# Tokens kept as even and odd halves, and one scratch copy of queries and keys for both uses

## Chip, core and metric

The kernel runs on one core of one Trainium2 chip. The metric is the device time of one launch in microseconds. The kernel before takes 4006.42 us, the median of 3 runs (4005.93 to 4008.66). Its arithmetic is FP32 throughout; where an operand is split in a rounded high part and a low rest (`fp32r`), several matmuls together give the precision of one in FP32.

## What is computed

`x` has 4 batches of 2048 tokens of 256 values (8192 tokens). After a layer norm, two blocks read the same rows and are added to `x`:

```
xn  = layernorm(x)
out = x + attention(xn) + ffn(xn)

# attention, 16 heads of 16:
q, k, v = xn@Wq.T+bq, xn@Wk.T+bk, xn@Wv.T+bv
q_hel, k_hel = einsum('bshd,hed->bshe', q or k, Whel) + bhel      # 64 per head, as 32 pairs
qn, kn = each pair scaled to length 1
qn = scramble(qn)     # (b,h,p,s,2) -> swap the last two axes -> reshape to (b,h,p,s,2)
kn = scramble(kn)
score = 0.5 * (q.k / 4) + 0.5 * (sum over pairs of qn.kn) / 32
out   = softmax(score) @ v, then @ Wo.T + bo

# ffn: one shared expert and 8 routed ones, hidden width 128, best 2 by sqrt(softplus(logit))
```

What matters for the change is `scramble`. The swap and the reshape put, for a pair p, the first components of all 2048 tokens ahead of the second components, and then cut this row of 4096 into pairs again. So row s of the scrambled array holds one component of tokens 2s and 2s+1 (modulo 2048): the first component for the rows below 1024, the second for those above. The helical part of a score row therefore needs its tokens as evens and odds. Softmax and the sum over keys don't depend on the order of the keys, and the order of the queries is only the order of the output's rows.

## The kernel before

The program has three stages in sequence: `tokens`, `attention`, `project`. (A second attention stage, for inputs whose scores are out of range, is behind a flag and isn't entered.)

**tokens** works on 16 tiles of 512 tokens (four to a batch; t is the tile, j its place in the batch). TensorE's order in a tile, written out by hand: two projections of queries (m = 0, 1; the keys are m = 2, 3), values and router logits for four groups of 128 tokens (line 368 with 264 columns), the two projections of keys, then the second layer of the expert network of tile t-1 with the transposition of this tile's gate (line 375) ahead of its last quarter, then the nine hidden layers of this tile (line 368 again) with the transposition of the next tile's x in between. A first tile has no second layer to do. ScalarE rounds queries and keys (`round_qk`, line 282), copies the pairs (`pairs_of`, line 287), loads its table for Silu (line 325), copies the turned gate (`copy_gate_t`, line 293), runs the Silus (line 299) and roundings (line 306) of the hidden layers, and loads the table for the next tile's exponentials (line 311). VectorE makes the low parts (`low_qk`, line 489), takes values and logits (lines 497, 499), computes the router's gate, normalises the next tile, weighs the hidden activations with the gate (`weigh_hid`, line 519) and makes their low parts (line 523).

The gate takes a way through DRAM. SyncE stores the turned gate (8 x 512) to `GS` (line 196), waits for it to land, and loads it back as `gate_b`, broadcast to 128 partitions (line 199, two loads of 1 MB). All DMAs of this stage are issued by SyncE in one order: load x of tile t+2; in the first batch a part of `hel_w` (line 150), which waits until the preceding tile's weights are stored; eight stores of the high and low parts of queries and keys to `QS` and `KS` (line 187), the values to `VS` after four of them; the gate's store and its loads; the sixteen stores of the pairs to `QE` and `KE` (line 207); in the first batch four stores of weights to `WS` (line 156); `PART` of the tile before (line 146).

The pairs are the even and the odd tokens of queries and keys, high and low: eight activations of 128x512 a tile, which read with a step of two and write `pairs`, from which 16 DMAs of 128 KB store them. So every query and key is stored twice, in token order (QS, KS) and as evens and odds (QE, KE).

**attention** runs over 64 heads, two buffers, software-pipelined. For each head TensorE computes 32 blocks of scores of 128 keys by 1024 queries (line 874, four matmuls each) and weighs the values with them (line 886). Between the scores of head n it does the preparation of later heads. Eight helical matmuls (`helical`, line 901) make 128 rows of 512 tokens each from `src`, which was loaded from QE and KE (lines 722 and 724, evens and odds in two blocks of partitions). The four of the key side belong to head n+1 and stand in the first half of head n; the four of the query side belong to n+2 and stand in the second half. All use the one PSUM bank `ps_h`, and each waits until VectorE has copied the one before (`take`, line 985). VectorE scales them to unit length in several passes and splits them in high and low; SyncE places these with 12 DMAs from SBUF to SBUF as rows of the operands (`place`, line 752), and then two rows of shifts (line 760). The rows of the plain scores come from QS and KS (`load_rows`, line 742). ScalarE does the exponentials (line 826).

**project** divides by the sums, multiplies with Wo and adds `PART` (which holds x and the expert network's result), in 16 tiles. For each, SyncE loads four blocks of 256 KB (`heads`, `scale`) and `part` of 512 KB (lines 1194 to 1197), and ScalarE's queue stores `out`, 512 KB (line 1203).

Of the kernel before, what the change touches and what calls it, by code (L numbers as in the profile page):

```python
# [7 lines left out]
F32 = mybir.dt.float32  # L8
F32R = mybir.dt.float32r
ALU = mybir.AluOpType  # L10
ACT = mybir.ActivationFunctionType
# [3 lines left out]
D = E // H  # L15
HX = 64
# [32 lines left out]
def tokens(nc, a):  # L49

    with ExitStack() as ctx:
# [18 lines left out]
        pairs = sb("pairs", [P, 2, 4, 2, TOK // 2])  # L70
        pairs_hi, pairs_lo = pairs[:, 0], pairs[:, 1]
# [25 lines left out]
        w_raw = pairs[:, :, :, :, :].rearrange("p r m o t -> p (r m o t)")[:, 0:EC * WCOLS].rearrange("p (c n) -> p c n", c=EC)  # L97
# [23 lines left out]
        qk_out, pairs_hi_ready, pairs_lo_ready, pairs_out = (  # L121
            sem("qk_out"), sem("pairs_hi_ready"), sem("pairs_lo_ready"), sem("pairs_out"))
# [10 lines left out]
        QK_OUT, PAIRS_OUT = 8 * 16, 16 * 16  # L133
        T = B * TILES

        with nc.Block() as block:

            @block.sync
            def _(sp):
                def load_x(t, j):  # L140

                    sp.dma_start(x[:, j], a["x"][bass.ds(t * TOK, TOK), :].rearrange("(s p) e -> p s e", p=P)).then_inc(x_in[j], 16)

                def store_y(t):
                    sp.wait_ge(y_ready, 2 * t + 2)
                    sp.dma_start(a["PART"][bass.ds(t * TOK, TOK), :].rearrange("(s p) e -> p s e", p=P), y[:, :, :]).then_inc(y_out, 16)
# [27 lines left out]
                def batch(b, first, last):  # L174
                    for j in range(TILES):
# [25 lines left out]
                        for part, (tile, ready) in enumerate(((pairs_hi, pairs_hi_ready), (pairs_lo, pairs_lo_ready))):  # L201
                            sp.wait_ge(ready, t + 1)
                            for m in range(4):
                                dst = a["QE"] if m < 2 else a["KE"]
                                rows = dst[bass.ds(b * H + (m % 2) * 8, 8)]
# [15 lines left out]
                sp.wait_ge(pairs_out, T * PAIRS_OUT)  # L221
# [37 lines left out]
            def _(act):  # L259
# [17 lines left out]
                def round_qk(t, m):  # L277
                    act.wait_ge(qk_ready, t * 4 + m + 1)
                    if m == 0:
                        wait(act, qk_out, t * QK_OUT)  # L280
                        wait(act, pairs_hi_ready, t)
                    act.activation(qk_hi[:, m, :], ps_qk[m], ACT.Identity, bias=a["bqk_sb"][:, m:m + 1]).then_inc(qk_hi_ready, 1)

                def pairs_of(t, tile, of, ready, done):
                    act.wait_ge(ready, t * 4 + 4)
                    for m in range(4):
                        last_copy = act.activation(tile[:, m], of[:, m, :].bitcast(F32).rearrange("p (t o) -> p o t", o=2), ACT.Copy)
                    last_copy.then_inc(done, 1)
# [19 lines left out]
                def batch(b, first, last):  # L308
                    for j in range(TILES):
# [10 lines left out]
                        wait(act, pairs_out, t * PAIRS_OUT)  # L320
                        if first and j == 0:
                            act.wait_ge(w_lo_ready, 2)
                        pairs_of(t, pairs_hi, qk_hi, qk_hi_ready, pairs_hi_ready)
                        pairs_of(t, pairs_lo, qk_lo, qk_lo_ready, pairs_lo_ready)
# [137 lines left out]
            def _(dve):  # L462
# [22 lines left out]
                def low_qk(t, m):  # L485
                    dve.wait_ge(qk_hi_ready, t * 4 + m + 1)
                    if m == 0:
                        wait(dve, pairs_lo_ready, t)
# [155 lines left out]
def attention(nc, a, every_key):  # L644

    run = "again_" if every_key else ""
    with ExitStack() as ctx:
# [63 lines left out]
        ROWS_IN, SRC_IN, PLACES = 4 * 16, 4 * 16, 6 * 16  # L711

# [606 lines left out]
```

## Time and profile before

| | |
|---|---|
| median of the runs | 4006.42 us |
| profiled execution | 4006.81 us, its span 4005.0 us |
| granted TensorE clock, mean | 0.974 of full speed |
| TensorE busy | 3796.5 us (95%) |
| ScalarE busy | 2651.5 us (66%) |
| VectorE busy | 2545.9 us (64%) |
| DMA moved | 508.35 MB in 263959 packets |

The span reaches from the first to the last instruction. A busy TensorE isn't a TensorE at its peak, as its matmuls are pipelined. A duration is that of one instruction; in brackets behind it stands how long its engine was idle before it, and what ended that. In the rows, PE is TensorE, PEld its weight loads, ACT ScalarE, DVE VectorE, POOL GpSimd, and SPq SyncE's queue: for its DMAs the duration is that of the issue, not of the transfer. The stages of the execution are roughly: tokens to 690 us, attention to 3845 us, project to the end.

### The profile page before, as it was taken

To read this page: it belongs to the slowest core of one execution; us is meant where nothing else is said; L and a number is where in the kernel's file an instruction comes from. 1 tells how busy PE (TensorE), PEld (TensorE's weight loads), DVE (VectorE), ACT (ScalarE), POOL (GpSimd) and SP (SyncE) were. 2 spreads that over 40 slices of the span, in tenths; PEclk is the share of its full clock that TensorE was granted. 3 is DMA by queue.
4 is the path that set the end of the run, shared out by engine and by line. 5 is a ranking of instruction groups with operands and counts; after the bars stand their busy time and mean duration, and the time that the engine had idled before them with its cause. 6 is when DMAs were issued, how large, how long until landed. Compare 5 with 4: busy or idle time off the path is not lost. (4 is left out here: it accounts for less than half of the span.)

```text
span 4005.0 us, 62953 instructions
## 1 busy us (share of the span) xinstructions
PE 3796.5 (95%) x21986; PEld 2727.0 (68%) x21986; DVE 2545.9 (64%) x3449; ACT 2651.5 (66%) x2918; POOL 110.1 (3%) x61
## 2 busy tenths in 40 slices
PE   7899998599999999999999999999999999999956
PEld 6888887366666666666666666666666666666634
DVE  6666665666666666666666666666666666666513
ACT  5555554477777777777777777777777777777720
POOL 1111211000000000000000000000000000000000
PEclk9999999799999999999999999999999999999978
DMA  6766664455444554444544554445444454455337
GB/s 208 235 205 198 192 197 153 103 111 111 109 104 109 112 112 105 104 104 108 113 108 107 110 112 105 109 108 113 108 104 104 106 113 110 105 111 111 85 106 247
DMA packets 263959, 508.35 MB, mean 127 GB/s; under 512 B 68884, under 2 KB 157746, under 8 KB 253498
## 3 DMA queue, kind: packets, MB, share of 16 engines
q1 hardware_dynamic: 255418, 498.79, 50.7%
q10 hardware_dynamic: 8448, 8.39, 0.6%
q8 instruction: 50, 0.82, 0.1%
q14 instruction: 43, 0.35, 0.0%
HBM read 188.40 MB, written 116.26 MB: 76 GB/s over the span
## 5 line engine op out<-in xcount | busy, mean ns | idle before, releaser
L826 ACT ACTIVATE sb_probs<-ps_attention 128x1024 f32<-128x1024 f32 x2048 | 1970.0, 1028 | 799.4 <-PE ps_attention L874 729.8
L874 PE MATMUL ps_attention<-sb_qa,sb_ka 128*128 128x512 f32 x4096 | 1302.7, 399 | 4.6 <-DMA sb_qb<-sb_shift_lo 4.6
L874 PE MATMUL ps_attention<-sb_qb,sb_kb 114*128 114x512 f32 x4096 | 1289.3, 396 | 0.0
L874 PEld LDWEIGHTS ps_attention<-sb_qa,sb_ka 128*128 128x128 f32 x4096 | 767.0, 190 | 280.6 <-issue 111.5
L886 PE MATMUL ps_attention<-sb_probs,sb_v_ones 128*32 128x512 f32 x8192 | 916.2, 593 | 0.0
L874 PEld LDWEIGHTS ps_attention<-sb_qb,sb_kb 114*128 114x128 f32 x4096 | 776.2, 189 | 180.9
L886 PEld LDWEIGHTS ps_attention<-sb_probs,sb_v_ones 128*32 128x32 f32 x8192 | 355.0, 110 | 450.6 <-issue 271.8
L1077 DVE COPY sb_o_sb<-ps_attention 128x512 f32<-128x512 f32 x64 | 44.3, 691 | 443.2 <-PE ps_attention L886 443.2
L985 DVE COPY sb_q_own<-ps_attention 128x512 f32<-128x512 f32 x128 | 88.0, 687 | 249.7 <-PE ps_attention L901 249.7
L368 PE MATMUL ps_tokens<-sb_xt_hi,sb_w_hi 128*128 128x512 f32 x416 | 173.6, 417 | 13.4 <-ACT sb_hid L299 8.4
L299 ACT ACTIVATE sb_hid<-ps_tokens,sb_b_sb 128x512 f32<-128x512 f32 x144 | 99.1, 688 | 117.5 <-PE ps_tokens L368 107.8
L368 PE MATMUL ps_tokens<-sb_xt_hi,sb_w_lo 128*128 128x512 f32 x416 | 170.3, 409 | 0.0
L368 PE MATMUL ps_tokens<-sb_xt_lo,sb_w_hi 128*128 128x512 f32 x416 | 169.3, 407 | 0.0
L1037 DVE TENSOR_REDUCE sb_row_max<-ps_attention 128x8 f32<-128x1024 f32 x128 | 150.8, 1220 | 22.2 <-PE ps_attention L919 22.2
L393 PE MATMUL ps_tokens<-sb_w_hi,sb_hid_hi 128*128 128x256 f32 x576 | 163.6, 284 | 0.0
L397 PE MATMUL ps_tokens<-sb_w_hi,sb_hid_lo 128*128 128x256 f32 x576 | 162.7, 282 | 0.8 <-DVE sb_hid_lo L523 0.8
L394 PE MATMUL ps_tokens<-sb_w_lo,sb_hid_hi 128*128 128x256 f32 x576 | 162.6, 282 | 0.0
L1216 PE MATMUL ps_project<-sb_wo,sb_normed 128*128 128x256 f32 x256 | 79.6, 480 | 77.0 <-DVE sb_normed L1231 77.0
L901 PE MATMUL ps_attention<-sb_q_src,sb_hel_w 98*128 98x512 f32 x256 | 104.6, 408 | 41.3 <-DMA sb_q_src<-QE 16.0
L985 DVE COPY sb_q_mate<-ps_attention 128x512 f32<-128x512 f32 x128 | 88.5, 691 | 85.6 <-PE ps_attention L901 85.6
L919 PEld LDWEIGHTS ps_attention<-sb_kb,sb_qb 48*128 48x128 f32 x1024 | 120.5, 190 | 23.5 <-issue 23.5
L1049 DVE TENSOR_SCALAR sb_shift_hi<-ps_attention 16x128 fp32r<-16x128 f32 x64 | 17.8, 279 | 185.1 <-PE ps_attention L927 185.1
(132 smaller groups left out, 4280.4 us busy)
## 6 DMA issues: line engine op xcount, KB each, us to landing
sb_ka<-sb_k_high SPq DMA_DIRECT2D x256, 256.0 KB, 4.4
sb_gate_b<-GS SPq DMA_DIRECT2D x32, 1024.0 KB, 6.3
sb_qa<-sb_q_high SPq DMA_DIRECT2D x128, 256.0 KB, 3.5
sb_qa<-sb_q_low SPq DMA_DIRECT2D x128, 256.0 KB, 4.7
sb_qb<-sb_q_high SPq DMA_DIRECT2D x128, 256.0 KB, 5.4
sb_kb<-sb_k_low SPq DMA_DIRECT2D x128, 256.0 KB, 5.5
QE<-sb_pairs SPq DMA_DIRECT2D x128, 128.0 KB
KE<-sb_pairs SPq DMA_DIRECT2D x128, 128.0 KB
```

The lines of the kernel that those rows point to most:

```text
L299: act.activation(hid[:, (j * NX + e) % RING, :], ps_a[:, e % 2, :], ACT.Silu, bias=a["b1_sb"][:, e:e + 1]).then_inc(silu_done, 1)
L368: mm = pe.matmul(out, lhs[l](c), rhs[r](c), start=(k == 0), stop=(k == len(terms) - 1))
L393: pe.matmul(out, hid_hi[:, e, s * P:(s + 1) * P], w2_hi[:, e, :], start=False, stop=False)
L394: pe.matmul(out, hid_hi[:, e, s * P:(s + 1) * P], w2_lo[:, e, :], start=False, stop=False)
L397: mm = pe.matmul(out, hid_lo[:, e, s * P:(s + 1) * P], w2_hi[:, e, :], start=False, stop=(e == NX - 1))
L826: act.activation(probs[:, tb % GROUP, half * HALF:(half + 1) * HALF], ps_s[:, BUF[k], :], ACT.Exp, scale=0.125).then_inc(exp_done, 1)
L874: mm = pe.matmul(ps_s[:, BUF[k], c * 512:(c + 1) * 512], rows[K][s][0:depth, tb * P:(tb + 1) * P], rows[Q][s][0:depth, at:at + 512], start ...
L886: mm = pe.matmul(ps_o[32 * c:32 * c + 32, :], v_ones[:, s, tb, :], probs[:, tb % GROUP, c * 512:(c + 1) * 512], start=(tb == 0), stop=(tb ...
L901: pe.matmul(ps_h, hel_w[:, mine, :], src[w][:, chunk * 512:(chunk + 1) * 512], start=True, stop=True).then_inc(hel_ready, 1)
L919: mm = pe.matmul(ps_s[:, SPARE[part], r * P:(r + 1) * P], q[:, blk * P:(blk + 1) * P], sample, start=True, stop=True)
L985: dve.tensor_copy(dst[:, chunk * 512:(chunk + 1) * 512], ps_h).then_inc(hel_out, 1)
L1037: dve.tensor_reduce(row_max[:, 0, part * half:(part + 1) * half], ps_s[:, SPARE[part], :].rearrange("p (r t) -> p r t", r=half), AX.X, ALU ...
```

## The change

The order of tokens within a batch changes: all evens come first, then all odds.

- **tokens.** A tile still is 512 consecutive tokens, but x is loaded so that the first two groups of 128 are its even tokens and the last two its odd ones. Queries and keys thus come out of the projections as 256 evens and 256 odds, and each store to QS or KS writes two runs of 256 tokens for each row, one in either half. `pairs`, its activations, its 16 DMAs a tile, QE and KE and their semaphores go. The weights' raw tile, which had shared the memory of `pairs`, has a tile of its own. PART is stored back in natural order.
- **attention.** `load_src` reads evens and odds from the halves of QS and KS, by four DMAs as before. The copy of the helical matmul's result reads PSUM with a step of two, so that each half of a tile holds the even and the odd score rows; `place` writes them as pieces of 512 tokens, twice as many as before. Value blocks are picked by a table, `V_SLOT`.
- **project.** A tile of 512 in the new order is 512 evens or odds of a batch, so `part` is loaded and `out` stored in rows of 1 KB that lie 2 KB apart.

```diff
-        pairs = sb("pairs", [P, 2, 4, 2, TOK // 2])
-        w_raw = pairs[...]
+        w_raw = sb("w_raw", [P, EC, WCOLS])
...
+                def token_rows(of, t):
+                    return of[bass.ds(t * TOK, TOK), :].rearrange("(g p q) e -> p q g e", g=2, q=2)
...
-                    sp.dma_start(x[:, j], a["x"][bass.ds(t * TOK, TOK), :].rearrange("(s p) e -> p s e", p=P))
+                    sp.dma_start(x[:, j].rearrange("p (q g) e -> p q g e", q=2), token_rows(a["x"], t))
...
-                                sp.dma_start(rows[:, part, :, j * TOK:(j + 1) * TOK],
-                                             src[:, m, :].bitcast(F32)).then_inc(qk_out, 16)
+                                sp.dma_start(rows[:, part].rearrange("h d (q t) -> h d q t", q=2)[:, :, :, j * TOK // 2:(j + 1) * TOK // 2],
+                                             src[:, m, :].bitcast(F32).rearrange("p (q t) -> p q t", q=2)).then_inc(qk_out, 16)
...
-                        for part, (tile, ready) in enumerate(((pairs_hi, pairs_hi_ready), (pairs_lo, pairs_lo_ready))):
-                            sp.wait_ge(ready, t + 1)
-                            for m in range(4):
...
-                                for parity in range(2):
-                                    sp.dma_start(rows[:, parity, part, :, j * TOK // 2:(j + 1) * TOK // 2],
-                                                 tile[:, m, parity, :]).then_inc(pairs_out, 16)
...
-                        pairs_of(t, pairs_hi, qk_hi, qk_hi_ready, pairs_hi_ready)
-                        pairs_of(t, pairs_lo, qk_lo, qk_lo_ready, pairs_lo_ready)
...
-                    part = (a["QE"], a["KE"])[w][bass.ds(n, 1)]
+                    rows = (a["QS"], a["KS"])[w][bass.ds(n, 1)]
...
-                            sp.dma_start(dst[:, c * HALF:(c + 1) * HALF].bitcast(F32),
-                                         tile[c * HX:(c + 1) * HX, :].bitcast(F32)).then_inc(placed, 16)
+                            sp.dma_start(dst.bitcast(F32).rearrange("p (q c i) -> p q c i", q=2, c=2)[:, :, c, :],
+                                         tile[c * HX:(c + 1) * HX, :].bitcast(F32).rearrange("p (q i) -> p q i", q=2)).then_inc(placed, 16)
...
-                    dve.tensor_copy(dst[:, chunk * 512:(chunk + 1) * 512], ps_h).then_inc(hel_out, 1)
+                    dve.tensor_copy(dst[:, :].rearrange("p (q i) -> p q i", q=2)[:, :, chunk * 256:(chunk + 1) * 256],
+                                    ps_h.rearrange("p (i q) -> p q i", q=2)).then_inc(hel_out, 1)
...
+                return of[b * S:(b + 1) * S, :].rearrange("(t q) e -> q t e", q=2)[j // 2, at:at + TOK, :].rearrange("(s p) e -> p s e", p=P)
```

## Rows read from the trace of the kernel before

**Rows 1.** Windows of tokens, attention, project: length, busy us by engine, clock, DMA share, GB/s.

```profile
60.00:640.00 580.00, 536.47 (x3233) 478.82 (x3232) 372.20 (x895) 320.12 (x504) 93.46 (x42) 0.96 0.65 204
...
720.00:3880.00 3160.00, 3098.22 (x18053) 2117.98 (x18053) 2060.60 (x2362) 2278.37 (x2335) 0.00 (x0) 0.99 0.48 107
3880.00:4005.00 125.00, 76.43 (x250) 58.96 (x248) 37.74 (x47) 0.00 (x0) 0.00 (x0) 0.83 0.72 248
```

**Rows 2.** Table of waits of TensorE: total us, times, longest.

```profile
PE ps_tokens L368 <- DVE sb_logit L499: 43.1, 15, 5.5
```

**Rows 3.** Time line of ScalarE (first mark of tile 1); windows between the marks.

```profile
77.08 0.59 ACT L293 ACTIVATE sb_gate_t<-ps_tokens 8x512 f32<-8x512 f32 x1 [4.34 <-PE ps_tokens L375]
...
77.08:100.60 23.52, 21.09 (x113) 17.59 (x111) 13.73 (x23) 12.70 (x21) 0.00 (x0) 1.00 0.61 198
121.56:143.44 21.88, 20.78 (x113) 17.66 (x111) 13.90 (x24) 12.71 (x20) 0.00 (x0) 1.00 0.62 203
165.10:185.56 20.46, 20.46 (x112) 17.52 (x111) 13.21 (x22) 12.71 (x21) 0.00 (x0) 1.00 0.62 209
206.39:229.01 22.62, 21.02 (x112) 17.51 (x111) 11.85 (x18) 12.71 (x21) 0.00 (x0) 1.00 0.58 192
250.65:270.50 19.85, 19.85 (x107) 16.91 (x107) 12.33 (x18) 12.60 (x21) 0.00 (x0) 1.00 0.67 219
```

**Rows 4.** Time line of SyncE's queue, tiles 1, 2 and 6; one row of VectorE.

```profile
80.09 1.36 SPq L196 DMA_DIRECT2D GS<-sb_gate_t  x1
85.51 0.82 SPq L199 DMA_DIRECT2D sb_gate_b<-GS  x2
...
90.44 1.90 DVE L519 TENSOR_TENSOR sb_hid<-sb_hid,sb_gate_b 128x512 f32<-128x512 f32 x3 [6.65 <-DMA sb_gate_b<-GS]
...
111.46 0.62 SPq L187 DMA_DIRECT2D QS<-sb_qk_hi  x1
...
284.22 1.17 SPq L187 DMA_DIRECT2D KS<-sb_qk_lo  x1
290.64 0.31 SPq L196 DMA_DIRECT2D GS<-sb_gate_t  x1
292.13 0.83 SPq L199 DMA_DIRECT2D sb_gate_b<-GS  x2
```

**Rows 5.** Groups of 60 to 640 us, shapes apart: count, busy us, mean ns, idle before.

```profile
L306 ACT ACTIVATE sb_hid_hi<-sb_hid 128x512 fp32r<-128x512 f32 x126 | 73.2, 622 | 3.6 <-DVE sb_hid L519 3.2
...
L287 ACT ACTIVATE sb_pairs<-sb_qk_hi 128x512 f32<-128x512 f32 x56 | 33.4, 668 | 1.3
```

**Rows 6.** Time line of tile 0, ScalarE, TensorE and VectorE.

```profile
26.69 2.33 ACT L287 ACTIVATE sb_pairs<-sb_qk_hi 128x512 f32<-128x512 f32 x4
...
33.33 0.75 PE L368 MATMUL ps_tokens<-sb_xt_hi,sb_w_hi 128*128 128x512 f32 x1 [4.16 <-ACT sb_hid L299]
...
35.65 0.40 DVE L611 SCALAR_TENSOR_TENSOR sb_gate<-sb_rank,sb_active 128x32 f32<-128x32 f32 x3
...
40.26 0.59 ACT L293 ACTIVATE sb_gate_t<-ps_tokens 8x512 f32<-8x512 f32 x1 [0.20 <-PE ps_tokens L375]
...
47.22 1.90 DVE L519 TENSOR_TENSOR sb_hid<-sb_hid,sb_gate_b 128x512 f32<-128x512 f32 x3 [4.29 <-DMA sb_gate_b<-GS]
```

**Rows 7.** Lines 207 and 187 by themselves: duration ns min/median/max, first and last start.

```profile
L207 SPq DMA_DIRECT2D QE<-sb_pairs x128: 598/612/1884, 43.2 to 666.1; - x128
...
L187 SPq DMA_DIRECT2D QS<-sb_qk_hi x32: 598/616/2401, 17.8 to 636.9; - x32
```

**Rows 8.** Time line of VectorE and TensorE, query side in mid-attention.

```profile
2040.30 1.22 DVE L1018 SCALAR_TENSOR_TENSOR sb_k_own<-sb_k_own,sb_k_work 128x1024 f32<-128x1024 f32 x1
2041.79 0.69 DVE L985 COPY sb_q_mate<-ps_attention 128x512 f32<-128x512 f32 x1 [0.28 <-PE ps_attention L901]
...
2044.26 0.68 DVE L985 COPY sb_q_own<-ps_attention 128x512 f32<-128x512 f32 x1
...
2045.56 0.40 PE L901 MATMUL ps_attention<-sb_q_src,sb_hel_w 98*128 98x512 f32 x1
```

More of the change, by code:

```diff
@@ L120, in tokens @@
         ln_step, stats_ready, rank_ready = sem("ln_step"), sem("stats_ready"), sem("rank_ready")
-        qk_out, pairs_hi_ready, pairs_lo_ready, pairs_out = (
-            sem("qk_out"), sem("pairs_hi_ready"), sem("pairs_lo_ready"), sem("pairs_out"))
+        qk_out = sem("qk_out")
         gate_out, gate_in = sem("gate_out"), [sem("gate_in0"), sem("gate_in1")]
@@ L132, in tokens @@
         LATE_LOWS = 3
-        QK_OUT, PAIRS_OUT = 8 * 16, 16 * 16
+        QK_OUT = 8 * 16
         T = B * TILES
@@ L280, in round_qk @@
                         wait(act, qk_out, t * QK_OUT)
-                        wait(act, pairs_hi_ready, t)
                     act.activation(qk_hi[:, m, :], ps_qk[m], ACT.Identity, bias=a["bqk_sb"][:, m:m + 1]).then_inc(qk_hi_ready, 1)
[L284 to L288, printed above, removed]
                 def copy_gate_t(t):
@@ L319, in batch @@
                         round_qk(t, 3)
-                        wait(act, pairs_out, t * PAIRS_OUT)
-                        if first and j == 0:
-                            act.wait_ge(w_lo_ready, 2)
-                        pairs_of(t, pairs_hi, qk_hi, qk_hi_ready, pairs_hi_ready)
-                        pairs_of(t, pairs_lo, qk_lo, qk_lo_ready, pairs_lo_ready)
                         act.preload_act_table_set(SILU_SET)
@@ L486, in low_qk @@
                     dve.wait_ge(qk_hi_ready, t * 4 + m + 1)
-                    if m == 0:
-                        wait(dve, pairs_lo_ready, t)
                     dve.scalar_tensor_tensor(out=qk_lo[:, m, :], in0=ps_qk[m], scalar=a["bqk_sb"][:, m:m + 1],
@@ L711, in attention @@
         ROWS_IN, SRC_IN, PLACES = 4 * 16, 4 * 16, 6 * 16
+        V_SLOT = [tb % 8 // 2 * SUB + tb // 8 * 2 + tb % 2 for tb in range(TB)]
         with nc.Block() as block:
@@ L717, in load_src @@
                 def load_src(n, w):
-                    part = (a["QE"], a["KE"])[w][bass.ds(n, 1)]
+                    rows = (a["QS"], a["KS"])[w][bass.ds(n, 1)]
                     for parity in range(2):
-                        r = 3 * D * parity
+                        r, at = 3 * D * parity, parity * HALF
                         sp.dma_start(src[w][r:r + 2 * D, :].bitcast(F32),
-                                     part[:, parity].rearrange("o a d t -> (o a d) t")).then_inc(src_in[w], 16)
+                                     rows.rearrange("o a d t -> (o a d) t")[:, at:at + HALF]).then_inc(src_in[w], 16)
                         sp.dma_start(src[w][r + 2 * D:r + 3 * D, :].bitcast(F32),
-                                     part[:, parity, 0].rearrange("o d t -> (o d) t")).then_inc(src_in[w], 16)
+                                     rows[:, 0].rearrange("o d t -> (o d) t")[:, at:at + HALF]).then_inc(src_in[w], 16)
                 def load_hel_w(n):
@@ L885, in weigh @@
                         for c in range(4):
-                            mm = pe.matmul(ps_o[32 * c:32 * c + 32, :], v_ones[:, s, tb, :], probs[:, tb % GROUP, c * 512:(c + 1) * 512],
+                            mm = pe.matmul(ps_o[32 * c:32 * c + 32, :], v_ones[:, s, V_SLOT[tb], :], probs[:, tb % GROUP, c * 512:(c + 1) * 512],
                                            start=(tb == 0), stop=(tb == TB - 1), tile_position=(0, 32 * c))
@@ L1196, in _ @@
                                      a["RS"][h:h + 8, j:j + 1, :].broadcast_to([8, D, 512])).then_inc(heads_in[slot], 16)
-                    sp.dma_start(part[:, slot], a["PART"][t * TOK:(t + 1) * TOK, :].rearrange("(s p) e -> p s e", p=P)).then_inc(part_in[slot], 16)
+                    sp.dma_start(part[:, slot], token_rows(a["PART"], b, j)).then_inc(part_in[slot], 16)
             @block.scalar
@@ L1202, in _ @@
                     act.wait_ge(out_ready, (t + 1) * 2)
-                    act.dma_start(a["out"][t * TOK:(t + 1) * TOK, :].rearrange("(s p) e -> p s e", p=P), out[:, t % 2]).then_inc(out_stored[t % 2], 16)
+                    act.dma_start(token_rows(a["out"], t // TILES, t % TILES), out[:, t % 2]).then_inc(out_stored[t % 2], 16)
                 for j in range(2):
```

13 lines of the change are left out of this document (5 added, 8 removed).

## The prediction

> **What bounds the kernel now.** I read the windows by stage first [rows 1]: what each engine is busy there, and the granted clock. TensorE leads in every window, so a microsecond is won only where it stands still or runs slowly. In the 3160 us of attention TensorE is busy 3098, and ScalarE and VectorE have some 30% to spare; nothing that only relieves them moves it. In the 580 us of the tokens stage TensorE is busy 536, which leaves 44 idle, and the DMA share is 0.65. The last 125 us (projection) are DMA-bound: share 0.72, TensorE 76 us busy. The table of waits gives the tokens stage's idle time a name [rows 2]: 43.1 us before the value and router matmuls (line 368), waiting for VectorE's evacuation of the logits, 15 times, longest 5.5 us. That mean of 2.9 us a tile hides two populations, which the third view separates.
>
> The third view is the time line of ScalarE by tile, cut into windows at two marks [rows 3]: the copy of the turned gate (line 293; the row of tile 1 stands there), and the table load that opens the next tile (line 311). Between them lie the hidden layer, the gate's way through DRAM and back, and the weighting. From one to the other:
> tile 1: 77.08 to 100.60 = 23.5 us; tile 2: 121.56 to 143.44 = 21.9; tile 3: 165.10 to 185.56 = 20.5; tile 4: 206.39 to 229.01 = 22.6; tile 5: 250.65 to 270.50 = 19.85. In tile 5 TensorE is busy through the whole window, so its 19.85 is the yardstick (tile 3's window is full too, so its 0.6 us more may not be to be had). Tiles 1 to 4 lose (23.52 + 21.88 + 20.46 + 22.62) - 4 x 19.85 = 9.1 us.
>
> The time line of SyncE's queue says why [rows 4]. In tile 1 the gate was in SBUF at 77.08 + 0.59 = 77.7, but its store to GS was issued at 80.09 and the broadcast load behind it only at 85.51, 5.4 us later, for the store had to land behind what was queued. In tile 6 the store goes out at 290.64, at once, and the load at 292.13, 1.5 us later. VectorE then stood 6.65 us for gate_b in tile 1. What made SyncE late is what it did before: in the preceding tile the sixteen stores of the pairs, which are in line ahead of the weight stores WS, and a load of `hel` that waits for these. The pattern repeats: behind tile 1's gate loads come pairs, WS, PART, x and `hel`, and tile 2's first QS store goes out at 111.46, though its rows were ready at about 102.6 (the mark at 100.60, 1.28 us of table load, 0.69 of rounding). From tile 5 on there are no WS stores, SyncE catches up, and the pairs cost nothing.
>
> **The change, part by part.** The result is measured against the profiled execution's 4006.81 us (span 4005.0, 1.8 around it); the median of the runs, 4006.42, lies 0.4 lower.
>
> *Pairs copies on ScalarE go* (128 activations, 8 a tile, 0.67 us each by [rows 5]). In tiles 1 to 15 they lie under TensorE's second layer: behind them ScalarE still waits 4.34 us for the turned gate [rows 3]. So 5.4 us a tile of ScalarE time is worth 0 and makes this wait 9.7. The wait `pairs_lo_ready` of VectorE and `pairs_hi_ready` of ScalarE go too; both had been met half a tile earlier. Worth 0.
>
> Tile 0 is different, having no second layer to hide anything [rows 6]. The copies start at 26.69 and take 4.6 us, the table load for Silu stands behind them, and TensorE stands 4.16 us for the first Silu. Without them the Silu starts about 27.9, and the 4.16 us disappear. They are not won whole: what is late next is the gate. TensorE may turn it when VectorE has it, at 35.65 + 0.40 = 36.05; eight small matmuls take some 1.1 us, so the gate's copy starts at about 37.2 instead of 40.26. The gate's landing, for which VectorE waits 4.29 us until 47.22, moves by the same 3.1 us, and behind it VectorE works without a break to the tile's end. Tile 0: -3.1. If the transposes (which need VectorE's normalised rows) came to bound instead, it would be less, at worst 1; if the landing too became quicker without the pairs' traffic behind it, 4.3.
>
> *256 pairs stores go from SyncE's queue* (16 a tile, 0.61 us each unblocked, 10 us a tile, and some 14 where the queue is full). In tiles 0 to 3 the WS stores follow the gate loads at once, SyncE has those 10 to 14 us back against the 8.9 us by which it was late in tile 2 (111.46 against 102.6), and the GS store goes out when the gate is there. Tiles 1 to 4 then run at the 19.85 of tile 5: -9.1. Lower bound 0 (the WS stores alone keep the queue late), upper bound 12, if the shorter stalls at the tile's end also save stretches at the lower clock behind them. From tile 5 on: 0, as TensorE paces these tiles.
>
> *QS and KS stores in two runs per row*, so 1 KB pieces for 2 KB. A QE store of 128 KB in 1 KB pieces issues in 0.61 us and a QS store of 256 KB in 2 KB pieces in 0.62, the medians of [rows 7], so piece size alone costs no issue time. The upper bound is a store in a full queue, the 1.17 us of tile 6's last KS store [rows 4]: then eight stores cost 4.4 us more a tile, 2.2 of them behind the VS store. That store's issue ends at 284.22 + 1.17 = 285.4 and GS is issued at 290.64, so 5.2 us of cover stand over 2.2. Taken as 0. *x, PART and out with the new token order* keep their 1 KB rows and counts: 0 in the tokens stage, where x is loaded two tiles ahead. In the projection, `part` and `out` are half of each tile's 2 MB (512 KB each, beside four loads of 256 KB), and DMA sets the pace [rows 1]; rows at twice the spacing could cost something or nothing, and I bound it by -1 and +5 and take 0, because both piece and byte counts stay.
>
> *src from QS and KS*: four DMAs as before, rows of 4 KB, only further apart in DRAM. The next head but one waits for them: 0. *Placement in 2 KB pieces*: same bytes, same twelve DMAs. The key rows are issued in mid-head and the shift rows behind them, and TensorE did not wait for either after the first head. In the prologue of attention the placements are on the path: +0.5, bounds 0 and 2.
>
> *The helical evacuation reads PSUM at a step of two* (line 985, 512 copies of 128x512). The trace has no such read by VectorE. What is nearest: these very copies unstrided, 0.690 us; and ScalarE's stride-two reads of SBUF in the pairs copies, 0.668, against its plain reads of the same size, 0.622 [rows 5], so +0.05. I take +0 to +0.05 for the copy. Bounds: 0 and twice the elements' time. The cover is in [rows 8]: the last helical matmul of the group, at 2045.56, needs the copy begun at 2044.26, which ends at 44.95, 0.61 before. Three lengthened copies precede it, with 0.28 us of idle time among them, so nothing is lost until the copy grows by (0.61 + 0.28) / 3 = 0.30 us. At +0.05: 0.
> The Trainium skill speaks against this edit. Advanced Engine Details and Errata, section PSUM Cachelines, has 8-byte lines and wants every two consecutive elements contiguous for best throughput; a step of two FP32 values takes one element from each line. By that rule this is the second rival below; by the plain-copy row it is 0. No row here shows it either way.
>
> Sum: 4006.8 - 3.1 - 9.1 + 0.5 = 3995.1, and 0.4 less for the median: 3995.
>
> **The rivals.**
> *A: the queue stays late.* The WS stores (four in each of tiles 0 to 3) and the VS store are the backlog, and twice as many pieces in the QS and KS stores add to it. For it: in tile 3 the lateness costs only 0.6 us though the pairs are the same, so lateness and loss don't go together simply. Against it: steady tiles have the same VS store and are on time. Then tile 0 gives 2 to 3 and tiles 1 to 4 a quarter, 2.3: about 4002, within 0.2%.
> *B: the evacuation slows and TensorE waits for it.* Place: the four helical matmuls in either half of a head. If a PSUM read at step two takes twice as long per element, the copy grows from 0.69 to about 1.22 us (1.22 is what a 1024-element operation takes in [rows 8]), +0.53. For the q group the last matmul is late by 3 x 0.53 - 0.89 = 0.70 us. The k group has the same matmuls with three like operations between its copies; I give it half, 0.35. That is 1.05 us a head, 66 over 63 heads; twelve copies in the prologue add 6. 3995 + 72 = 4067. It decides from a copy of 0.99 us up. For it: nothing measured here excludes it. Against: the stride-two reads that are measured cost ScalarE 7% [rows 5].
> *C: the projection pays* for rows at twice the spacing, or a DRAM pattern of four dimensions issues more slowly than any row here: +5 to +15, so 4000 to 4010.
>
> **How the numbers follow.** The forecast has 0.61, A 0.20, B 0.12, C 0.07. A measurement of this kernel can tell 0.2% from no change, 8 us, so the border to "same" is at 3998.4. The forecast's own bounds: 4006.4 less 1 to 4.3 (tile 0), less 5 to 12 (tiles 1 to 4), plus 0 to 2: 3990 to 4002, mostly below 3998. Faster: 0.60; same: A and the upper end of the rest, 0.23; slower: B and half of C, 0.17. The range reaches up over A and most of C, and leaves out B and little else: 3986 to 4010.
>
> **What would show it.** Right: ScalarE busy about 85 us less; tile 0's 4.16 us stall gone and its gate copied near 37; the broadcast load issued 1.5 us behind the GS store in tiles 1 to 4 as well, no wait of VectorE for gate_b above 1 us, the marks 19.9 us apart throughout; the waits for the logits down from 43 to some 35 us; attention unchanged to a few us; line 985 at 0.69 to 0.74. Wrong: a copy of line 985 near 1.2 us with TensorE waiting on line 901 (B); a GS store that still lands late (A); a projection longer than 125 us (C). I would be wrong too if the later tiles changed their length, as I have found nothing in them that waits for the pairs.

## The result, and the profile after

The changed kernel takes 3996.66 us (median of 8 runs, 3990.8 to 4002.16), the kernel before in the same batch 4007.59 (8 runs, 4005.93 to 4011.03). The ratio is 0.997, 95% interval 0.996 to 0.9981. Timed a second time in a later batch it took 3994.03 (6 runs, 3990.7 to 3998.1), ratio 0.9967 (0.9955 to 0.9979), the kernel before beside it 4008.96 (10 runs). By the medians of each batch the gain is 10.9 and 14.9 us, some 0.3%. The profiled execution took 3996.81 us, span 3995.0.

The windows by stage, cut at events: columns as in [rows 1]. The first window is the one of [rows 1]. The second goes from the first score matmul to the small matmul that closes attention, the third from there to the end.

```profile
60.00:640.00 580.00, 545.64 (x3320) 487.93 (x3319) 380.36 (x912) 258.02 (x397) 98.90 (x43) 0.96 0.50 153
743.24:3831.26 3088.02, 3085.03 (x18019) 2109.54 (x18020) 2022.53 (x2326) 2274.77 (x2332) 0.00 (x0) 1.00 0.49 106
3831.26:3995.00 163.74, 80.61 (x258) 62.11 (x258) 45.66 (x50) 0.00 (x0) 0.00 (x0) 0.75 0.64 214
```

The same two cuts in the kernel before:

```profile
755.46:3844.05 3088.59, 3085.61 (x18018) 2109.94 (x18018) 2023.45 (x2328) 2275.03 (x2332) 0.00 (x0) 1.00 0.48 106
3844.05:4005.00 160.95, 79.81 (x258) 61.63 (x258) 45.66 (x50) 0.00 (x0) 0.00 (x0) 0.76 0.65 217
```

Attention begins 12.2 us sooner (755.46 against 743.24), lasts as long (3088.6 and 3088.0), and the last stage gives 2.8 us back in this execution. So all that is won is won ahead of attention. In the tokens stage the DMA share fell from 0.65 to 0.50 and ScalarE's busy time from 320 to 258 us.

Where in the tokens stage: the windows between the two marks of [rows 3], tiles 1 to 4, of the changed kernel.

```profile
74.52:94.41 19.89, 19.89 (x108) 16.98 (x106) 14.65 (x24) 12.60 (x20) 0.00 (x0) 1.00 0.82 261
115.01:134.93 19.92, 19.92 (x108) 16.99 (x107) 14.27 (x24) 12.60 (x20) 0.00 (x0) 1.00 0.80 260
155.67:175.56 19.89, 19.89 (x108) 16.98 (x106) 14.11 (x23) 12.61 (x20) 0.00 (x0) 1.00 0.76 240
196.40:216.20 19.80, 19.80 (x107) 16.89 (x106) 12.33 (x18) 12.61 (x20) 0.00 (x0) 1.00 0.47 160
```

They sum to 79.5 us, against 88.5 in [rows 3]: 9.0 us less, and TensorE is busy through each. SyncE's queue in tile 1 (compare [rows 4]):

```profile
75.14 0.29 SPq L197 DMA_DIRECT2D GS<-sb_gate_t  x1
76.60 0.82 SPq L200 DMA_DIRECT2D sb_gate_b<-GS  x2
77.47 4.36 SPq L157 DMA_DIRECT2D WS<-sb_hel  x4
...
96.42 0.65 SPq L188 DMA_DIRECT2D QS<-sb_qk_hi  x1
```

The gate's store goes out as soon as the gate is there (74.52 + 0.59), and the broadcast load follows 1.46 us later instead of 5.4. The next tile's first QS store goes out at 96.42, its rows having been rounded at about 96.4; before, it was 8.9 us late.

The table of waits of the changed kernel (total us, times, longest), its rows for the gate's way and for the logits:

```profile
ACT sb_gate_t L278 <- PE ps_tokens L355: 141.3, 16, 9.3
PE ps_tokens L348 <- DVE sb_logit L477: 34.8, 14, 4.4
DVE sb_hid L497 <- DMA sb_gate_b<-GS: 4.7, 6, 3.4
SPq L200 <- DMA GS<-sb_gate_t: 17.9, 16, 1.2
```

TensorE's wait for the logits is down from 43.1 us [rows 2] to 34.8. This is where the late gate had reached TensorE. Tile 2's first value matmul shows it, in the kernel before:

```profile
103.82 0.59 PE L368 MATMUL ps_tokens<-sb_w_hi,sb_xt_hi 128*128 128x264 f32 x1 [5.50 <-DVE sb_logit L499]
```

and in the changed one:

```profile
97.64 0.39 PE L348 MATMUL ps_tokens<-sb_w_hi,sb_xt_hi 128*128 128x264 f32 x1 [2.33 <-DVE sb_logit L477]
```

VectorE waits for the broadcast gate and weighs the hidden activations late. So ScalarE rounds the last of them late, loads its table late (100.60) and rounds the queries late. VectorE waits for that rounding before it takes the logits, and only then does TensorE stand. After the change 14 waits are left: 4.44 us in tile 1 and 2.33 in each of thirteen later tiles, which becomes important below.

Tile 0 after the change, on ScalarE, TensorE and VectorE (compare [rows 6]):

```profile
26.93 1.28 ACT L305 ACT_TABLE_LOAD   x1
...
35.96 0.40 DVE L589 SCALAR_TENSOR_TENSOR sb_gate<-sb_rank,sb_active 128x32 f32<-128x32 f32 x3
...
36.41 1.57 PE L355 MATMUL ps_tokens<-sb_ident,sb_gate 128*128 128x128 f32 x8 [2.77 <-DVE sb_gate L589]
...
38.02 0.59 ACT L278 ACTIVATE sb_gate_t<-ps_tokens 8x512 f32<-8x512 f32 x1 [3.65 <-PE ps_tokens L355]
...
45.01 1.90 DVE L497 TENSOR_TENSOR sb_hid<-sb_hid,sb_gate_b 128x512 f32<-128x512 f32 x3 [3.35 <-DMA sb_gate_b<-GS]
```

The stall for the first Silu has gone, and TensorE stands 2.77 us for the gate instead. The gate's copy is 2.2 us sooner (40.26 to 38.02), and so is its landing (47.22 to 45.01).

Line 964 of the changed kernel by itself, the copy that now reads PSUM at a step of two (ns, min/median/max):

```profile
L964 DVE COPY sb_q_own<-ps_attention x128: 681/690/693, 695.8 to 3720.3; 128x512 f32<-128x512 f32 x128
L964 DVE COPY sb_q_mate<-ps_attention x128: 690/692/692, 697.4 to 3722.1; 128x512 f32<-128x512 f32 x128
```

### The profile page after: what moved, and what is told of

Same layout as the page of the kernel before. It is cut to its first block and busy times, and to the rows that moved or that the text cites. A ratio compares the mean times of both kernels' runs of the same rounds, so it can differ in the third digit from the quotient of the medians.

```text
span 3995.0 us, 62346 instructions
## 1 busy us (share of the span) xinstructions
PE 3794.3 (95%) x21986; PEld 2725.4 (68%) x21986; DVE 2547.3 (64%) x3449; ACT 2577.4 (65%) x2790; POOL 110.1 (3%) x61
## 5 line engine op out<-in xcount | busy, mean ns | idle before, releaser
L1057 DVE COPY sb_o_sb<-ps_attention 128x512 f32<-128x512 f32 x64 | 44.3, 692 | 443.2 <-PE ps_attention L865 443.2
L964 DVE COPY sb_q_mate<-ps_attention 128x512 f32<-128x512 f32 x128 | 88.5, 692 | 85.7 <-PE ps_attention L880 85.7
L898 PEld LDWEIGHTS ps_attention<-sb_kb,sb_qb 48*128 48x128 f32 x1024 | 120.5, 190 | 23.5 <-issue 23.5
```

The costliest lines, as they stand in the source:

```text
L898: mm = pe.matmul(ps_s[:, SPARE[part], r * P:(r + 1) * P], q[:, blk * P:(blk + 1) * P], sample, start=True, stop=True)
L964: dve.tensor_copy(dst[:, :].rearrange("p (q i) -> p q i", q=2)[:, :, chunk * 256:(chunk + 1) * 256], ps_h.rearrange("p (i q) -> p q i", q= ...
```

## Experiments

The batches had their own runs of the kernel before: 4008.63 us in the first, 4008.18 in the second, 4008.96 in the third. Ratios are to these.

**1. Nothing of the pairs, the old token order.** The kernel before without copies and stores; the helical rows are loaded from the halves of the full rows instead, with the same bytes and number of pieces, so they hold the wrong tokens. Experiments 3 and 4 load them in the same way.

```diff
-                        pairs_of(t, pairs_hi, qk_hi, qk_hi_ready, pairs_hi_ready)
-                        pairs_of(t, pairs_lo, qk_lo, qk_lo_ready, pairs_lo_ready)
...
-                                    sp.dma_start(rows[:, parity, part, :, j * TOK // 2:(j + 1) * TOK // 2],
-                                                 tile[:, m, parity, :]).then_inc(pairs_out, 16)
...
-                    part = (a["QE"], a["KE"])[w][bass.ds(n, 1)]
+                    rows = (a["QS"], a["KS"])[w][bass.ds(n, 1)]
```

> The kernel before without the pairs: neither the 128 ScalarE copies nor the 256 stores, src read from contiguous halves of QS and KS (so helical rows get the wrong tokens), everything else in the old order. My theory (the pairs held SyncE's queue late in tiles 1 to 4 and ScalarE in tile 0; the token order costs 3 to 4 us in the projection): 13 us less than before, so about 3994, and 2 to 3 less than the changed kernel; the projection as before, 161 us from the last attention matmul to the end. Rival (the new token order gives or costs nothing, the 2.8 us in the projection are chance): 11 less, equal to the changed kernel.

Measured: 3992.38 us (3990.12 to 3995.15, 5 runs), ratio 0.9961 (0.9948 to 0.9975). GS at 75.39 in tile 1, the broadcast load at 76.86, the mark windows of tiles 1 and 2 19.89 and 19.93. The removal alone gives the whole gain; everything that the new token order adds (1 KB pieces, strided evacuation, strided rows) costs no more than the few us between this run and the two timings of the changed kernel (3996.7 and 3994.0). Its last stage took 164.6 us, with plain rows, where the theory had expected 161: the length of that stage doesn't follow from the token order, and the whole gain was 16 us, not 13.

**2. Only ScalarE's copies left out.** The stores stay, wait for no copy, and store what the tile held from the start. Two small things are added: GpSimd fills the unused part of the tile with zeros at the start, and the gate's first store waits for its setup.

```diff
-                        wait(act, pairs_out, t * PAIRS_OUT)
...
-                        pairs_of(t, pairs_hi, qk_hi, qk_hi_ready, pairs_hi_ready)
-                        pairs_of(t, pairs_lo, qk_lo, qk_lo_ready, pairs_lo_ready)
```

> The kernel before with only the ScalarE copies of the pairs left out (the 16 stores a tile stay and store what the tile holds, not waiting for anything). Theory: ScalarE counts in tile 0 alone, so its 4.2 us stall goes, the gate's copy moves from 40.3 to about 38, and 2 us are won; tiles 1 to 4 keep 22 to 23.5 us between gate copy and table load. About 4006. Rival (ScalarE's 5.4 us a tile matter in every tile): over 8 us won.

Measured: 4006.68 us (4003.8 to 4009.64, 11 runs), ratio 0.9997 (0.9988 to 1.0006): 1.5 us by the medians, not to be told from nothing. The queue of SyncE in tiles 1 and 2, the wait of VectorE in this kernel, and the mark of tile 5:

```profile
77.62 1.16 SPq L198 DMA_DIRECT2D GS<-sb_gate_t  x1
83.00 0.82 SPq L201 DMA_DIRECT2D sb_gate_b<-GS  x2
...
121.51 1.51 SPq L198 DMA_DIRECT2D GS<-sb_gate_t  x1
```

```profile
DVE sb_hid L513 <- DMA sb_gate_b<-GS: 32.2, 11, 7.7
...
247.61 0.59 ACT L294 ACTIVATE sb_gate_t<-ps_tokens 8x512 f32<-8x512 f32 x1 [9.19 <-PE ps_tokens L371]
```

The mark of tile 1 is 3.0 us sooner (74.08), but the load is still issued 5.4 us behind the store. The mark windows of tiles 1 to 4 sum to 90.1 us (23.2, 23.5, 21.7, 21.8), 1.6 more than before, and the stretches between them to as much less. So the 3.0 us of tile 0 are still there at the mark of tile 5 (247.61 against 250.65), and the queue itself is sooner too: tile 1's GS store goes out at 77.62 against 80.09. From that mark to the one of tile 15 this execution takes 405.7 us and the kernel before 403.5; that difference is no larger than the one between two executions of the changed kernel (404.0, and 401.6 in experiment 7). So the 2 us expected are neither excluded nor shown by the times. Tiles 1 to 4 keep their stall without the copies, and outside tile 0 some 70 us of busy ScalarE time were worth nothing that shows.

**3. Only the stores left out.** The copies stay.

```diff
-                                    sp.dma_start(rows[:, parity, part, :, j * TOK // 2:(j + 1) * TOK // 2],
-                                                 tile[:, m, parity, :]).then_inc(pairs_out, 16)
```

> The kernel before with only the 16 pairs stores a tile left out (ScalarE still copies; src read from contiguous halves of QS and KS, so helical rows get the wrong tokens). Theory: the marks of tiles 1 to 4 go to 19.9 us apart, 9 to 10.5 us won (the 9.1 forecast and a little of tile 0, where the stall for Silu stays); the gate load issues 1.5 us behind the gate store. Rival (the WS and VS stores are the backlog): under 3 us won.

Measured: 3994.2 us (3993.18 to 3995.22, 6 runs), ratio 0.9966 (0.9954 to 0.9978). SyncE's queue in tile 1, and TensorE's wait for the logits:

```profile
77.09 0.29 SPq L196 DMA_DIRECT2D GS<-sb_gate_t  x1
78.56 0.82 SPq L199 DMA_DIRECT2D sb_gate_b<-GS  x2
```

```profile
PE ps_tokens L358 <- DVE sb_logit L489: 32.2, 15, 2.3
```

The mark windows are 19.90, 19.93, 19.93 and 19.81. The stores are the cost, 14 us by themselves, more than the 9 to 10.5 expected. At the mark of tile 5 this kernel is 11.6 us ahead of the kernel before (239.06 against 250.65); the rest comes in tiles 5 to 15 (400.6 us against 403.5 from mark to mark), where executions of one kernel differ by nearly as much (404.0 and 401.6). The copies beside the stores make 1.8 us by the medians (against experiment 1), which can't be told from nothing. In the profiles they show in tile 0: its gate's copy starts at 41.01 with them and at 37.34 without. At the first score the two kernels are 0.3 us apart (740.69 and 740.43).

**4. The stores in number, but an eighth of the bytes.** Sixteen a tile as before, 32 tokens of each row for 256.

```diff
-                                    sp.dma_start(rows[:, parity, part, :, j * TOK // 2:(j + 1) * TOK // 2],
-                                                 tile[:, m, parity, :]).then_inc(pairs_out, 16)
+                                    sp.dma_start(rows[:, parity, part, :, j * TOK // 2:j * TOK // 2 + 32],
+                                                 tile[:, m, parity, 0:32]).then_inc(pairs_out, 16)
```

> The kernel before with the same 16 pairs stores a tile, each with 32 instead of 256 tokens (128 B pieces, an eighth of the bytes); ScalarE still copies; src read from contiguous halves of QS and KS. It asks whether SyncE's issue time (16 x 0.61 us) or the bytes behind it made the queue late. If issue time: SyncE is busy 10 us a tile as before, tiles 1 to 4 still lose half or more of their 9 us, 0 to 5 us won. If bytes: issue stays unblocked at 0.6 and the weights' stores land early, so the loss goes as in the run without stores: 9 us or more won.

Measured: 3995.49 us (3991.99 to 3999.36, 8 runs), ratio 0.9968 (0.9958 to 0.9979). SyncE's queue from tile 1 to tile 2:

```profile
77.07 0.29 SPq L196 DMA_DIRECT2D GS<-sb_gate_t  x1
80.62 0.83 SPq L199 DMA_DIRECT2D sb_gate_b<-GS  x2
81.49 2.54 SPq L207 DMA_DIRECT2D QE<-sb_pairs  x4
...
101.66 0.62 SPq L187 DMA_DIRECT2D QS<-sb_qk_hi  x1
```

Four small stores still take 2.54 us of SyncE, 0.63 each, as long as the large ones take unblocked [rows 7]; all sixteen take 11.3 us in this tile, against 14.1 in the kernel before. SyncE remains some 3 us late with the next tile's QS (101.66; its rows were ready at about 98.3), and tile 1's gate load is issued 3.55 us behind its store (1.83 in tile 2). Yet GS goes out at once and the mark windows are 19.9. So the loss was in the bytes that the queue had to move ahead of the gate, not in the sixteen issues. The later tiles store as many bytes of pairs and lose nothing, so these aren't enough alone; what share the stores of weights have isn't shown, as no run leaves those out.

**5. Plain rows in the projection.** The changed kernel; `PART` is read and `out` written at contiguous rows (the diff shows the first), so rows of the output are exchanged.

```diff
-                    sp.dma_start(part[:, slot], token_rows(a["PART"], b, j)).then_inc(part_in[slot], 16)
+                    sp.dma_start(part[:, slot], a["PART"][t * TOK:(t + 1) * TOK, :].rearrange("(s p) e -> p s e", p=P)).then_inc(part_in[slot], 16)
```

> The changed kernel, but the projection loads part and stores out in blocks of 512 adjacent rows, as before (so rows of the output are exchanged). Theory (rows 2 KB apart cost the projection 3 to 4 us): 3 us less than the changed kernel, about 3993.5, and the projection back to 161 us from the last attention matmul to the end. Rival (the new order costs elsewhere, in the 4 KB or 2 KB pieces of attention, or nothing): equal to the changed kernel, 3996 to 3997.

Measured: 3993.54 us (3990.59 to 3994.82, 5 runs), ratio 0.9961 (0.9947 to 0.9974), last stage 161.1 us.

**6. The helical evacuation unstrided.** The changed kernel with the copy as it was before, so that helical rows land at other tokens.

```diff
-                    dve.tensor_copy(dst[:, :].rearrange("p (q i) -> p q i", q=2)[:, :, chunk * 256:(chunk + 1) * 256],
-                                    ps_h.rearrange("p (i q) -> p q i", q=2)).then_inc(hel_out, 1)
+                    dve.tensor_copy(dst[:, chunk * 512:(chunk + 1) * 512], ps_h).then_inc(hel_out, 1)
```

> The changed kernel with the helical copy reading PSUM in plain order (so helical rows land at other tokens). Theory: the read at a step of two costs VectorE nothing, the copy stays at 0.690 us, the time equal to the changed kernel within 1 us. Rival (it costs where the profile doesn't show it, in PSUM access beside TensorE's writes): 2 to 4 us less.

Measured: 3993.53 us (3992.38 to 3994.85, 5 runs), ratio 0.9964 (0.995 to 0.9977). The line by itself:

```profile
L964 DVE COPY sb_q_own<-ps_attention x128: 681/690/692, 693.9 to 3718.8; 128x512 f32<-128x512 f32 x128
L964 DVE COPY sb_q_mate<-ps_attention x128: 690/692/692, 695.5 to 3720.6; 128x512 f32<-128x512 f32 x128
```

The same 0.690 and 0.692 us as with the step of two.

**7. The changed kernel again.** Experiments 5 and 6 both stood 3.1 us below the changed kernel's first timing, and neither profile had a place for it. So it was timed beside the third batch, unaltered.

> The changed kernel itself, unaltered, beside the next two. What is open: plain rows in the projection (3993.5 us) and the plain evacuation (3993.5 us) each stood 3.1 us below the changed kernel's 3996.7 us, but they were timed in another batch, and the cuts in the profiles (attention and projection) show no difference that would carry it. Theory 1 (neither costs anything, 3 us is the scatter between batches): it comes at 3993 to 3995 us here, ratio to the kernel before 0.9963 to 0.9968. Theory 2 (each of the two costs some 3 us): it comes again at 3996 to 3998 us, ratio 0.9970 or more.

Measured: 3994.03 us. The 3 us were scatter between two timings of one kernel: neither the strided rows nor the strided evacuation costs anything that can be told. Its last stage took this long:

```profile
3827.82:3988.90 161.08, 77.13 (x258) 59.67 (x258) 45.67 (x50) 0.00 (x0) 0.00 (x0) 0.79 0.63 217
```

One kernel, twice profiled, 163.7 and 161.1 us in the same stage; the other kernels lie between 160.8 and 165.2. The 2.8 us that the first profile gave back there are no effect of the change.

**8. Values first, on the changed kernel.** The wait for the logits that was left (34.8 us) is a matter of order: VectorE takes the first low part of queries and keys (0.74 us, and it waits for ScalarE's rounding) before the values and logits whose PSUM TensorE wants back.

```diff
-                        low_qk(t, 0)
                         wait(dve, v_out, t * 16)
                         take_vr(t, j, 0)
+                        take_vr(t, j, 1)
+                        low_qk(t, 0)
+                        take_vr(t, j, 2)
                         low_qk(t, 1)
-                        for s in range(1, SUB):
-                            take_vr(t, j, s)
+                        take_vr(t, j, 3)
```

> The changed kernel with VectorE's order at the start of a tile changed: it takes values and logits of the first two groups before the low part of the queries, which has to wait for ScalarE's table load and rounding. It computes the whole reference. Theory: the 34.8 us that TensorE waits for the logits (14 times 2.3 to 4.4) are VectorE's, stuck behind ScalarE, and not ScalarE's time; they go nearly whole, and with them the stretches at the lower clock behind each (1 to 1.5 us a tile): 33 to 55 us less, 3942 to 3964. Rival (something else is late 1 us behind, the ScalarE rounding or the next bank): under 15 us less.

Measured: 3958.65 us (3956.13 to 3959.68, 4 runs), ratio 0.9876 (0.9861 to 0.9892). That is 38 us below the first timing of the changed kernel and 35 below the second. Two rows of its waits:

```profile
PE ps_tokens L348 <- DVE sb_logit L477: 1.7, 1, 1.7
PE ps_tokens L355 <- DVE sb_gate L590: 20.3, 16, 2.7
```

The wait for the logits is gone, and a new one has come for the gate: TensorE reaches its turning about 1.1 us before VectorE has it.

**9. The same order, on the kernel before.** The edit is that of experiment 8.

> The kernel before with the order of VectorE alone changed: values and logits of token groups 0 and 1 ahead of the first low part of queries and keys. Everything of the change left out. Theory 1 (the logit wait and the late gate copy are two separate losses, 43.1 us and 9 to 12 us): it wins about as much as on the changed kernel (38 us), so 3968 to 3973 us, and the marks of tiles 1 to 4 are still up to 3 us longer than the others. Theory 2 (they overlap: where VectorE takes the logits earlier, ScalarE's copies are met earlier and the gate is held up more): it wins 25 us or less, 3983 us or more.

Measured: 3978.06 us (3976.9 to 3983.92, 5 runs), ratio 0.9927 (0.9914 to 0.9941), between the two theories' times; the profiled execution, 3983.92 us, was the longest of the five. The profile decides for the second in kind: the two losses overlap. The mark windows of tiles 1 to 4 are no longer 88.5 us but 102.2:

```profile
73.68:99.79 26.11, 22.32 (x104) 18.42 (x103) 14.32 (x24) 12.72 (x20) 0.00 (x0) 0.87 0.64 200
117.80:144.00 26.20, 22.35 (x104) 18.35 (x103) 14.34 (x24) 12.72 (x20) 0.00 (x0) 0.87 0.64 201
161.78:186.88 25.10, 22.36 (x112) 18.66 (x111) 14.41 (x25) 12.73 (x20) 0.00 (x0) 0.93 0.66 207
205.61:230.42 24.81, 21.94 (x113) 18.41 (x112) 11.93 (x19) 12.71 (x21) 0.00 (x0) 0.96 0.64 203
```

SyncE's queue in tiles 1 and 2, the store of tile 2 in the kernel before, then VectorE's first weighting in tile 1 from its time line, and its wait for the broadcast gate in the table of waits:

```profile
72.38 5.55 SPq L187 DMA_DIRECT2D KS<-sb_qk_hi  x1
...
80.68 1.27 SPq L196 DMA_DIRECT2D GS<-sb_gate_t  x1
86.08 0.83 SPq L199 DMA_DIRECT2D sb_gate_b<-GS  x2
...
125.09 1.24 SPq L196 DMA_DIRECT2D GS<-sb_gate_t  x1
```

```profile
124.34 1.46 SPq L196 DMA_DIRECT2D GS<-sb_gate_t  x1
```

```profile
90.66 1.90 DVE L519 TENSOR_TENSOR sb_hid<-sb_hid,sb_gate_b 128x512 f32<-128x512 f32 x3 [10.29 <-DMA sb_gate_b<-GS]
```

```profile
DVE sb_hid L519 <- DMA sb_gate_b<-GS: 44.6, 9, 10.4
```

The gate is there at 73.68 + 0.59 = 74.3, 3.4 us sooner than before, but its store goes out at 80.68 against 80.09: the same moment. VectorE's weighting starts at 90.66 against 90.44 [rows 4]. From one GS store to the next it is 44.4 us, as it is 44.3 in the kernel before and 43.9 in experiment 2, though the engines were given different things to do in each. In tiles 1 to 4 of the kernel before, the pace is set by SyncE's queue and not by any engine; whatever an engine gains there, it waits for the queue. It was not ScalarE's copies that took it, as theory 2 had it. At the mark of tile 5 the kernel is only 2.3 us ahead (248.36 against 250.65), at the first score 25.0 (730.43 against 755.46). Seen from the other side, taking the pairs away is worth 0.9927 to 0.9876, about 20 us, once the order is right, where it was 11 to 15.

**10. The gate sooner as well.** Experiment 8, and the third low part (0.65 us) behind the softplus, for TensorE needs it only at its first hidden matmul.

```diff
                         dve.reciprocal(inv[:, :, :], one_ex[:, :, :])
-                        low_qk(t, 2)
...
                         dve.tensor_tensor(softplus[:, :, :], log_soft[:, :, :], soft[:, :, :], ALU.add).then_inc(soft_ready, 1)
+                        low_qk(t, 2)
                         low_qk(t, 3)
```

> The changed kernel with values first, as in the run that gave 3958.7 us, and also the third low part of queries and keys (0.65 us) behind the softplus instead of ahead of it, so that the gate is made 0.65 us sooner. In the run before TensorE waited 20.3 us in 16 turns of the gate for VectorE's gate (about 1.1 us in a tile). Theory 1 (that wait ends on VectorE's chain): the wait falls to some 10 us and the time by 8 to 10, to 3948 to 3951 us. Theory 2 (ScalarE's log or GpSimd's top-two sets the gate instead): no change within 2 us, 3957 to 3961. Slower if TensorE then waits for the third low part at its first hidden matmul: over 3961.

Measured: 3948.59 us (3947.02 to 3951.16, 5 runs), ratio 0.9852 (0.9839 to 0.9866): 10 us less, and 60 less than the kernel before. It is the fastest of all. Two rows of its waits:

```profile
PE ps_tokens L355 <- DVE sb_gate L590: 10.2, 15, 2.0
DVE sb_hid L497 <- DMA sb_gate_b<-GS: 7.9, 11, 2.7
```

The wait for the gate halved, as theory 1 had it: 10.1 us less, some 0.65 in each of 15 tiles.

## Why the prediction was right, and where it was off

The forecast was 3995 us and the sum behind it 3995.1 for the profiled execution; that one took 3996.8, and the medians were 3996.7 and 3994.0. The cause was right, the stores' bytes in one queue, though part of the agreement is luck. Two executions of the changed kernel lie 6 us apart (3996.8 and 3990.7). Tile 0 gave less than its term, the stretches between the marks gave more, and the last stage took 2.8 us that belong to no term. Step by step:

- *Pairs copies worth 0 in tiles 1 to 15*: right. ScalarE's wait for the turned gate grew from 66.6 to 141.3 us, and experiment 2 gave 1.5 us for all copies, those of tile 0 with them. Their size was off: "ScalarE busy about 85 us less" counted 128 times 0.67 us, and it was 74.1 less (2651.5 to 2577.4). Consecutive activations overlap in the profile; the four of [rows 6] take 2.33 us together, and 128 / 4 x 2.33 is 74.6. A busy time goes by that pitch, not by the mean duration of one.
- *Tile 0, -3.1*: the mechanism was right, the term too large. The 4.16 us stall went and the gate became what is late, but the copy started at 38.02 instead of 37.2: VectorE had the gate at 36.36 (not 36.05), and the eight matmuls took 1.57 us, not 1.1. The landing moved by 2.2, the mark of tile 1 by 2.6. Experiment 2 shows the gain by itself, 3.0 us at the mark of tile 5 with the stores still there: it doesn't depend on the second term.
- *The stores leave SyncE's queue, -9.1 in tiles 1 to 4*: right, -9.0 by the windows, and experiments 3 and 4 show the cause, their bytes. The row that decided it was the 1.5 us against 5.4 from the GS store to the load [rows 4]. The forecast had reckoned in issue time, though, 10 to 14 us of SyncE against 8.9 of lateness. Experiment 4 keeps 11.3 of the 14.1 us and loses the stall all the same. A further 2.1 us, which the upper bound had allowed for, came too: the four stretches between the marks (100.60 to 121.56 and the three after it, up to the mark of tile 5) sum to 85.09 us before and 83.01 after, at a granted clock of 0.84, 0.84, 0.92 and 0.84 before and 0.92 in all four after. The third, where the clock was the same, took as long (20.83 and 20.84). From the mark of tile 5 to that of tile 15 0.5 us of the 13.6 was lost again (403.5 us before, 404.0 after). That is scatter: the repeat of the changed kernel took 401.6 us there.
- *The logits' wait down to some 35*: 34.8. Here the forecast stopped short of a question: it saw two populations in the 43.1 us and explained one of them. The other, 2.33 us a tile, was an order on VectorE that could be changed, worth nearly three times the whole change.
- *1 KB pieces in QS and KS, 0*: right. The stores of the high parts to KS take 1.60 us in the median, before 1.44, the other three kinds 0.66 to 0.90, within 0.05 of before, and GS goes out on time.
- *Prologue of attention, +0.5*: tile 15's first table load is 12.8 us sooner (633.46 to 620.62), the first score 12.2: +0.6 (from tile 15's mark +0.9, in the repeat +1.1).
- *The helical evacuation, 0*: right, and for a simpler reason than the cover worked out from [rows 8]. The copy didn't change at all. The Trainium skill, Advanced Engine Details and Errata, section PSUM Cachelines, asks for pairs of consecutive elements; in this copy by VectorE, 128x512 FP32 from PSUM, one element of each pair is taken at a time and it costs 0.690 us either way. The measurement decides, so rival B had no ground here.
- *Projection, 0*: right. "A projection longer than 125 us" was a bad test. 125 us is the length of a window chosen by hand [rows 1]; the stage takes 161 us in the kernel before and scatters by some 4 us between executions of equal work; by it, rival C would have been believed on the first profile (2.8 us longer). Experiment 5 alone would have confirmed it, 161.1 us with plain rows. Experiment 1 (164.6 with plain rows) and the repeat (161.1 with strided ones) refuted it.
- *Rival A, the queue stays late*: refuted by the GS rows, in every tile. The mark "no wait of VectorE for gate_b above 1 us" holds from tile 1 on in this profile; tile 0 keeps one of 3.35 us, which the forecast had left standing there.

## What to carry over

A stall that repeats in some tiles only and is gone in others points to a queue: compare when the store of a small value is issued and when the load behind it is, in a tile with and in one without the stall, and ask how many bytes stand ahead of it. What an engine gains ahead of a queue that is behind its work can be lost in that queue (here 3.4 us became nothing), so the queue comes first. Then look at the wait that repeats in every tile alike: here an order of two instructions, 0.74 us in the wrong place, was worth more than 34 MB of traffic.

## What the runs showed that was not expected

- A VectorE copy of 128x512 FP32 out of PSUM takes the same 690 ns contiguous and at a step of two.
- A DMA issue of SyncE for QE took 0.612 us in the median moving 128 KB, and 0.607 moving an eighth of that. Behind many bytes in the queue single issues took longer, 5.55 us for one in experiment 9.
- A queue behind its work keeps its own time. With values first, the gate came 3.4 us sooner and its store went out at 80.68 us against 80.09. Where tile 0's store itself went out 2.7 us sooner (experiment 2), tile 1's did so by 2.5.
- The last stage varied between 160.8 and 165.2 us over twelve profiles of kernels whose work there is the same but for the addresses. Its granted clock was 0.76 and 0.75 in the two executions at the head of this part and 0.79 in the repeat, but also 0.79 in experiment 1, which took 164.6 us there, so that clock doesn't set it. What does wasn't found.
- The ten tiles from the mark of tile 5 to that of tile 15 took 400.6 to 405.7 us in profiles of kernels with VectorE in its first order. In such a program a difference of 3 us between two profiles needs a repeat before it is explained.
